# One static row of 320 expert slots in place of iterations of 40

## The chip, the cores and the metric

The kernel runs on one core of one Trainium2 chip. The metric is the device time of one launch in microseconds (us); it is the median of several runs, and lower is better. TensorE (PE), VectorE (DVE), ScalarE (ACT), GpSimd (POOL) and SyncE (SP) run side by side and meet only at semaphores; each of them works through its own instructions in order.

## What is computed

Eight batches of 512 tokens with 128 channels go through a sandwich of three residual layers:

```
x = x + 0.5 * ffn(layernorm(x))      # called F0 below
x = x + mixer(layernorm(x))
x = x + 0.5 * ffn(layernorm(x))      # called F1 below, same weights
```

The ffn is a mixture of experts that is computed densely. A router takes the softmax over 64 experts and keeps the top 8, normalised; every token goes through all 64 experts of 32 hidden channels, weighted with the router's value (mostly zero), and through two shared experts of 256 hidden channels:

```
probs = softmax(xf @ router_w + router_b); tw, ti = top_k(probs, 8); tw = tw / sum(tw)
h = silu(xf @ W1 + B1) @ W2 + B2;  acc = acc + cw[:, None] * h     # for each expert
```

The mixer is a state-space layer: an input projection, a causal convolution with 4 taps, a scan over the 512 tokens with 4 heads of 64 and a state of 128 (computed in 4 tiles of 128 tokens), a gate, an RMS norm and an output projection. A batch's mixer needs its F0, its F1 needs its mixer. Batches are independent of one another.

## The kernel before

**Blocks.** The hidden channels of the ffn are cut into 20 blocks of 128: 4 shared ones and 16 routed ones with four experts each. One block on one batch is `up` (three matmuls of 512 columns, since inputs and weights are split into a high and a low part, L582 to L584), the Silu on ACT (L854), for a routed block the product with its gate on DVE (L1084), and `down` (L596), which adds into one accumulator bank, `acc_ps`. The up results go round in three banks, so `up` waits until the block three back has been read. The downs follow three blocks behind (`LAG`). The gates of a block are the router's weights, spread over partitions: ACT writes them to `weights`, SP stores them in DRAM (`rows_out`, L540, 4 DMAs for each run) and copies them back, each row to 32 partitions (`gate_in`, L553, 4 DMAs for each block), into a ring of four. A run is the 20 blocks of one batch and one layer, F0 or F1. Behind its last down ACT copies the accumulator to `ffn_y` (L845), PE transposes that (L605) and DVE adds it to `x_res` (L1095). `b2q` (L593) is a matmul that opens the accumulator with the second bias.

**Iterations.** The order of the work is written out by hand in slots. An iteration has 40 slots: in slots 0 to 19 the blocks of F0 of batch i+1, in 20 to 39 those of F1 of batch i-1, and beside them the mixer of batch i and the routers of batches i+2 (F0) and i-1 (F1). The table `AT` says in which slot each step of mixer and routers stands. Every engine walks through the slots in order and issues what it has in each. There are eleven iterations, from -2 to 8. The first has no blocks, the next two have one run each, iterations 1 to 6 have two, and the last two one each. Iterations 2 to 5 are a hardware loop, the rest is unrolled; in the loop the counts that semaphores are compared with lie in registers.

**Mixer.** It uses four more banks, a to d, in an order that is fixed by `USES`: a step that writes a bank waits until the one before has been read. In slots counted from the mixer's first: `xnT` (transposes of the normalised batch, bank a) in 2, `dt` in 6, the fills (projections) in 6 to 17, softplus in 12 and 13, `sums`, `seg` and `decays` in 17 to 19, and for each of four tiles t, at 4t behind: `pre` and `tok` (20), `main` (23), `yT` (26), `out` (28, L707, bank a, read by DVE in L1022).

**ACT's tables.** Silu and the exponentials lie in different tables, and ACT loads a table (1.28 us) to change. `exps` (L754 to L766) does both the router's exponential and the softplus of the mixer between two loads, `decays` (L770 to L780) has two loads of its own.

**Before the slots.** `prepare_phase` is a block of its own with a barrier behind it. It loads all arrays in the layout of the reference, with many short rows, and transposes the mixer's weights and the biases on PE. `x_res` is loaded with one DMA for all batches.

Of the kernel before, what the change touches and what calls it, by code (L numbers as in the profile page):

```python
# [14 lines left out]
TOKENS = BATCHES * SEQ  # L15
TILES = TOKENS // P
# [9 lines left out]
GATE_DMAS = EPB  # L26
RING = 5
UP_BANKS = 3
GATE_RING = 4
LAG = 3  # L30
# [9 lines left out]

ORDER = [("shared", ROUTED + e) for e in range(SHARED)] + [("routed", e) for e in range(ROUTED)]


class Signal:

    def __init__(self, sem, credit):
        self.sem, self.credit = sem, credit

    def at(self, n):
        return n + (1 + self.credit)


def done(signal, n):

    return signal.sem, signal.at(n)


class Signals:  # L60


    def __init__(self, nc, ctx, phase, names, credits=()):
        self.all = {}
        for name in names:
            self.all[name] = Signal(ctx.enter_context(nc.semaphore(f"{phase}_{name}")), 0)
        for name, credit in dict(credits).items():
            self.all[name] = Signal(ctx.enter_context(nc.semaphore(f"{phase}_{name}")), credit)

    def __getitem__(self, name):  # L70
        return self.all[name]

    def give_credits(self, eng):
        for s in self.all.values():
            if s.credit:
                eng.sem_inc(s.sem, s.credit)
# [10 lines left out]
def prepare_phase(nc, m, a):  # L90
    with ExitStack() as ctx:
        def sb(name, shape, dt=F32):
            return ctx.enter_context(nc.sbuf_tensor(f"prep_{name}", shape, dt))

        w1_raw = m.w1_raw
        col_rows = sb("col_rows", [N_COLS, P])
        row_vals = sb("row_vals", [1, N_ROWS])
        sb2_rows = sb("sb2_rows", [ES, D])
        win = sb("win", [P, 2 + CB, D])
        win_dt = sb("win_dt", [NH, D])  # L100
        wout_raw = sb("wout_raw", [P, DI])
        ps = ctx.enter_context(nc.psum_tensor("prep_ps", [P, 8, 512], F32))
        s = Signals(nc, ctx, "prep", [
            "x_in", "small_in", "win_in", "zeroed", "consts", "b2q_zeroed", "b2q_in",
            "cols_ps", "cols", "rows_ps", "rows", "exp_a", "sb2_ps", "z_ps", "z_hi",
            "chan_ps", "chan_hi", "wout_ps"])

        with nc.Block() as block:
            @block.sync
            def _(sp):  # L110
                sp.dma_start(win[:, :, :], a["W_in"][0:(2 + CB) * P, :].rearrange("(b p) d -> p b d", p=P)
                             ).then_inc(s["win_in"].sem, 16)
                sp.dma_start(win_dt[:, :], a["W_in"][(2 + CB) * P:, :]).then_inc(s["win_in"].sem, 16)
                sp.dma_start(m.x[:, :].rearrange("p (t d) -> p t d", d=D),
                             a["u"].rearrange("b (t p) d -> p (b t) d", p=P)).then_inc(s["x_in"].sem, 16)

                def vals_in(lo, hi, src):
                    sp.dma_start(row_vals[0:1, lo:hi], src.rearrange("(a n) -> a n", a=1)
                                  ).then_inc(s["small_in"].sem, 16)

                vals_in(0, E, a["router_b"])
                vals_in(E, E + NH, a["dt_bias"])
                vals_in(E + NH, E + 2 * NH, a["A_log"])
                vals_in(E + 2 * NH, N_ROWS, a["D_param"])
                sp.dma_start(sb2_rows[:, :], a["sb2"]).then_inc(s["small_in"].sem, 16)
                sp.dma_start(w1_raw[:, 0:ROUTED * P].rearrange("p (e h) -> p e h", h=HE),
                              a["w1"].rearrange("e d h -> d e h")).then_inc(m.w1_in, 16)
                sp.dma_start(w1_raw[:, ROUTED * P:].rearrange("p (e h) -> p e h", h=HS),
                              a["sw1"].rearrange("e d h -> d e h")).then_inc(m.w1_in, 16)
                sp.dma_start(m.w2[:, 0:ROUTED * P].rearrange("p (b d) -> p b d", d=D),  # L130
                             a["w2"].rearrange("e h d -> (e h) d").rearrange("(b p) d -> p b d", p=P)
                             ).then_inc(m.w2_in, 16)
                sp.dma_start(m.w2[:, ROUTED * P:].rearrange("p (b d) -> p b d", d=D),
                             a["sw2"].rearrange("e h d -> (e h) d").rearrange("(b p) d -> p b d", p=P)
                             ).then_inc(m.w2_in, 16)

                sp.wait_ge(s["x_in"].sem, 16)
                sp.wait_ge(s["b2q_in"].sem, 64)

            @block.scalar  # L140
            def _(act):
                act.dma_start(m.conv_w[:, :, :], a["conv_w"].rearrange("(b p) o k -> p b (o k)", p=P)
                              ).then_inc(s["small_in"].sem, 16)
                act.dma_start(m.router_w[:, :], a["router_w"]).then_inc(s["small_in"].sem, 16)

                def rows_in(lo, hi, src):
                    act.dma_start(col_rows[lo:hi, :], src).then_inc(s["small_in"].sem, 16)

                rows_in(0, ROUTED, a["b1"].rearrange("(b e) h -> b (e h)", e=EPB))
                rows_in(ROUTED, BLOCKS, a["sb1"].rearrange("e (b h) -> (e b) h", h=P))  # L150
                rows_in(BLOCKS, BLOCKS + CB, a["conv_b"].rearrange("(b p) -> b p", p=P))
# [12 lines left out]
                act.wait_ge(s["rows_ps"].sem, 1)
                nc.scalar.activation(m.rows[:, :], ps[:, 1, 0:N_ROWS], ACT.Copy).then_inc(s["rows"].sem, 1)
# [71 lines left out]

# [1014 lines left out]
```

## Time and profile before

| what | value |
|---|---|
| median of 3 runs | 818.11 us (816.52 to 819.85) |
| the profiled execution's own time | 815.43 us |
| its span, first to last instruction | 813.7 us |
| mean granted clock of TensorE | 0.982 |
| busy: PE / DVE / ACT / POOL | 749.5 / 454.3 / 419.1 / 216.8 us |
| share of the chain that ended last | PE 78%, SP's queue 6%, DVE 4%, ACT 3% |
| DMA | 77.16 MB, 95 GB/s |

The profile page cuts the span in 40 slices. PE is at 9 tenths or more in nearly all of them; the exceptions are the first two slices, one near 130 us and several at the end. Table loads on ACT are 39 (11 + 11 in `exps`, 8 + 8 in `decays`, 1 before).

### The profile page before, as it was taken

How to read it: one execution, taken by the hardware profiler on the slowest of the kernel's cores; microseconds unless marked ns; L12 is line 12 of the kernel's file. 1: busy time of each engine (PE TensorE's matmuls, PEld its weight loads, DVE VectorE, ACT ScalarE, POOL GpSimd, SP SyncE). 2: the span in 40 equal slices, each digit the busy share in tenths (PEclk: the TensorE clock that was granted, in tenths of full speed). 3: DMA queues.
4: the chain of work that ended last, by engine and by line, in shares of the span. 5: the costliest groups of instructions: out<-in, count | busy, mean ns of one | idle time of the engine just before them, and what ended most of it. 6: DMA issues, size and time to landing. Idle time of an engine off the chain costs nothing.

```text
span 813.7 us, 11865 instructions
## 1 busy us (share of the span) xinstructions
PE 749.5 (92%) x3102; PEld 494.6 (61%) x3102; DVE 454.3 (56%) x1221; ACT 419.1 (52%) x712; POOL 216.8 (27%) x368
## 2 busy tenths in 40 slices
PE   1397997899999999999999999999999999799796
PEld 1363665666767666666767666666766666567452
DVE  0434556675666556574656656574646557737323
ACT  1453583476444844476444844476445843654432
POOL 1302026214420352114320352024310432432200
PEclk9999999999999999999999999999999999799799
DMA  8143430332433234332434244332434242024043
GB/s 217 52 126 82 115 99 8 91 94 70 123 103 104 66 110 124 92 100 68 124 96 109 59 121 122 85 100 69 122 89 122 54 126 83 13 68 135 25 124 103
DMA packets 61695, 77.16 MB, mean 95 GB/s; under 512 B 18424, under 2 KB 26328, under 8 KB 61656
## 3 DMA queue, kind: packets, MB, share of 16 engines
q1 hardware_dynamic: 60660, 76.49, 34.4%
q8 instruction: 16, 0.26, 0.1%
q10 hardware_dynamic: 868, 0.19, 0.1%
q14 instruction: 23, 0.19, 0.1%
q0 software_dynamic: 128, 0.03, 0.0%
HBM read 72.44 MB, written 4.19 MB: 94 GB/s over the span
## 4 chain that ended last, share of the span: by engine, by line
PE 78%; SPq 6%; DVE 4%; ACT 3%; issue 3%; POOL 2%; DMA 2%; DVEq 0%; POOLq 0%; ACTq 0%
PE acc_ps L596 29%; PE up_ps L582 8%; PE up_ps L583 8%; PE up_ps L584 8%; SPq L553 6%; PE d_ps L726 3%; PE c_ps L681 2%; PE c_ps L627 2%; PE acc_ps L593 2%; PE b_ps L605 2%; PE a_ps L707 2%; PE c_ps L605 1%; DMA gates<-gate_rows 1%; PE d_ps L721 1%; PE c_ps L690 1%
## 5 line engine op out<-in xcount | busy, mean ns | idle before, releaser
L596 PE MATMUL acc_ps<-hidden,w 128*128 128x512 f32 x640 | 329.1, 597 | 3.6 <-DVE hidden L1084 3.5
L1084 DVE TENSOR_TENSOR hidden<-up_ps,gates 128x512 f32<-128x512 f32 x256 | 176.2, 690 | 260.5 <-ACT up_ps L854 203.1
L854 ACT ACTIVATE up_ps<-up_ps,cols 128x512 f32<-128x512 f32 x256 | 168.8, 662 | 255.8 <-PE up_ps L584 255.6
L582 PE MATMUL up_ps<-xn_hi,w_hi 128*128 128x512 f32 x320 | 238.7, 746 | 2.1 <-POOL xn_lo L1144 0.8
L596 PEld LDWEIGHTS acc_ps<-hidden,w 128*128 128x128 f32 x640 | 110.4, 190 | 37.0 <-DVE hidden L1084 11.3
L583 PE MATMUL up_ps<-xn_lo,w_hi 128*128 128x512 f32 x320 | 128.5, 401 | 0.0
L584 PE MATMUL up_ps<-xn_hi,w_lo 128*128 128x512 f32 x320 | 128.1, 400 | 0.0
L582 PEld LDWEIGHTS up_ps<-xn_hi,w_hi 128*128 128x128 f32 x320 | 61.8, 193 | 87.0 <-issue 53.2
L583 PEld LDWEIGHTS up_ps<-xn_lo,w_hi 128*128 128x128 f32 x320 | 62.0, 194 | 63.5 <-issue 62.1
L584 PEld LDWEIGHTS up_ps<-xn_hi,w_lo 128*128 128x128 f32 x320 | 61.3, 191 | 14.8
L854 ACT ACTIVATE hidden<-up_ps,cols 128x512 f32<-128x512 f32 x64 | 43.8, 688 | 32.6 <-PE up_ps L584 30.8
L1124 POOL TENSOR_TENSOR logits_sb<-logits_sb,peak 128x256 f32<-128x256 f32 (+1 forms) x11 | 8.9, 810 | 174.1 <-DVE peak L914 174.1
L1153 POOL TENSOR_TENSOR seg_rhs<-dA,upto 128x512 f32<-128x512 f32 x32 | 32.3, 1042 | 59.4 <-DVE dA L964 59.4
L1167 POOL TENSOR_TENSOR dx_after<-tok,dt_after 128x256 f32<-128x256 f32 x24 | 15.1, 627 | 102.8 <-ACT tok L827 102.8
L726 PEld LDWEIGHTS d_ps<-dx,mix 128*128 128x128 f32 x256 | 33.4, 193 | 7.0 <-issue 5.4
L1034 DVE SCALAR_TENSOR_TENSOR gate_chan<-a_ps,conv_w,gate_chan 128x511 f32<-128x511 f32 (+2 forms) x48 | 35.7, 744 | 2.2 <-ACT gate_chan L814 1.6
L726 PE MATMUL d_ps<-dx,mix 128*128 128x64 f32 x256 | 32.9, 272 | 3.5 <-DVE mix L1000 3.2
L1170 POOL TENSOR_TENSOR dx<-tok,dt 128x256 f32<-128x256 f32 x32 | 21.8, 680 | 30.9 <-ACT tok L827 30.9
L1186 POOL TENSOR_SCALAR mean_sq<-sum_sq 128x1 f32<-128x1 f32 x32 | 6.3, 197 | 81.8 <-ACT square L834 81.6
L1000 DVE TENSOR_TENSOR mix<-seg,cb_mask 128x512 f32<-128x512 f32 x32 | 25.7, 804 | 1.1
L1144 POOL TENSOR_TENSOR xn_lo<-r_xT,xn_hi 128x512 fp32r<-128x512 f32 x16 | 20.7, 1292 | 10.5 <-ACT xn_hi L792 10.5
L827 ACT ACTIVATE tok<-c_ps 128x512 f32<-128x512 f32 x32 | 18.9, 591 | 8.6 <-PE c_ps L691 8.6
(183 smaller groups left out, 1077.7 us busy)
## 6 DMA issues: line engine op xcount, KB each, us to landing
gates<-gate_rows SPq DMA_DIRECT2D x1024, 64.0 KB, 2.0
gate_rows<-weights SPq DMA_DIRECT2D x64, 32.0 KB, 1.7
out_x<-x_res SPq DMA_DIRECT2D x8, 256.0 KB, 2.6
prep_win<-in_W_in SPq DMA_DIRECT2D x1, 384.0 KB
hidden<-in_sw SPq DMA_DIRECT2D x1, 256.0 KB, 8.9
w<-in_sw SPq DMA_DIRECT2D x1, 256.0 KB, 6.6
prep_wout_raw<-in_W_out ACTq DMA_DIRECT2D x1, 128.0 KB
b2q<-in_b POOLq DMA_DIRECT2D x4, 8.0 KB, 5.0
```

Of the source, the lines that this page charges most:

```text
L553: sp.dma_start(gates[q * HE:(q + 1) * HE, slot, :], m.gate_rows[side, q, j:j + 1, :].to_broadcast([HE, SEQ])).then_inc(s[f"gate_in{slot}"] ...
L582: nc.tensor.matmul(o, wh, xn_hi[:, side, :], start=True, stop=False)
L583: nc.tensor.matmul(o, wh, xn_lo[:, side, :], start=False, stop=False)
L584: nc.tensor.matmul(o, wl, xn_hi[:, side, :], start=False, stop=True).then_inc(s["up_ready"].sem, 1)
L596: nc.tensor.matmul(acc_ps[:, :], m.w2[:, j * P:(j + 1) * P], hidden[:, n % RING, :], start=False, stop=k == BLOCKS - 1).then_inc(s["down_d ...
L605: last = nc.tensor.transpose(o[:, t * P:(t + 1) * P], tile, m.ident[:, :])
L726: last = nc.tensor.matmul(d_ps[:, h * HD:(h + 1) * HD], mix[:, t % 2, h, :], dx[:, t % 2, h * HD:(h + 1) * HD], start=True, stop=True)
L854: nc.scalar.activation(o if routed(it, n) else hidden[:, n % RING, :], o, ACT.Silu, bias=m.cols[:, j:j + 1]).then_inc(s["silu_done"].sem, 1)
L1000: nc.vector.tensor_tensor(mix[:, t % 2, :, :], seg[:, t, :, :], cb_mask[:, t % 2, :].unsqueeze(1).to_broadcast([P, NH, P]), ALU.mult).then ...
L1034: nc.vector.scalar_tensor_tensor(chan[:, f - 2, back:], ps[:, 0:SEQ - back], m.conv_w[:, f - 2, TAPS - 1 - back:TAPS - back], chan[:, f - ...
L1084: nc.vector.tensor_tensor(hidden[:, n % RING, :], up_ps[k % UP_BANKS][:, :], gates[:, slot, :], ALU.mult).then_inc(s["gated"].sem, 1)
L1153: nc.gpsimd.tensor_tensor(seg_rhs[:, t, :, :], dA[:, t, :].unsqueeze(2).to_broadcast([P, NH, P]), m.upto[:, :].unsqueeze(1).to_broadcast([ ...
```

## The change

All blocks stand in one row of 320 slots, and each engine's program is one Python loop over the slots -20 to 335, unrolled in full. Sixteen runs follow one another without a gap: F0 of batches 0 to 4, then F1 of 0, F1 of 1, F0 of 5, F1 of 2, F0 of 6, F0 of 7, and F1 of 3 to 7. The mixer of batch b has its slot 0 at slot 30 + 30 b. A router stands at fixed distances ahead of its run (`RT`): statistics 17 slots ahead, `xnT` 13, logits 11, exponential 9, `cwT` 3. Each router is done by itself (before, an iteration did two at once) and uses bank b alone. There is no hardware loop, and every wait is on a constant.

Besides:
- the downs of a run's block 0 stand one slot later, beside those of block 1, and `b2q` stands behind block 4
- the router's exponential and the mixer's softplus stand apart, each with table loads of its own
- `hidden` has a ring of 6 in place of 5
- the host packs the arrays so that each is one DMA with long rows; batch 0 is loaded first, then w1 of the shared blocks; w1 is split into its high and low part in five chunks, by ACT and by DVE or POOL; the mixer's weights are split beside run 0
- nothing stands ahead of the slots: there is no block with a barrier

```
-SLOTS = 2 * BLOCKS
-TAIL = LAG + 8
-RING = 5
...
+RUNS = [(0, 0), (0, 1), (0, 2), (0, 3), (0, 4), (1, 0), (1, 1), (0, 5), (1, 2), (0, 6), (0, 7),
+        (1, 3), (1, 4), (1, 5), (1, 6), (1, 7)]
+SLOTS = BLOCKS * len(RUNS)
+SSM_FIRST, SSM_EVERY = 30, 30
+RING = 6
...
+RT = dict(stats=-17, moments=-17, rstd=-16, xn=-15, xnT=-13, logits=-11, peak=-11, shifted=-10, exp=-9,
+          top=-7, rest=-7, top_probs=-6, cwq=-5, cwT=-3, rows_out=0,
+          ffn_y=BLOCKS + LAG, ffn_yT=BLOCKS + LAG + 1, store=BLOCKS + LAG + 5)
...
+MT = dict(stats=-5, moments=-5, rstd=-4, xn=-2, xnT=2, xT_lo=3, dt=6, neg_abs=7, exp=12, softplus=13,
+          time=13, sums=18, taps=[1, 1, 2], conv_silu=4, seg_rhs=[15, 15, 16, 16], seg=[18, 18, 18, 19],
+          decays=18, pre=20, mix=21, main=23, y=23, state_dec=21, yT=26, rms=27, out=28)
...
+WT = dict(hi=[-15, -13, -13, -9, -9], lo=[-14, -12, -12, -8, -8], mixer=9, mixer_lo=10)
+LO_ENGINE = ["dve", "dve", "pool", "dve", "pool"]
...
-            with eng.Fori(first, last + 1) as i:
-                run(Iteration(eng, first, i), Iteration(eng, first, i - 1))
...
+    sp.dma_start(m.x[:, 0, :], a["x"][:, 0, :]).then_inc(s["x0_in"], 16)
+    sp.dma_start(m.w1_raw[:, 0:SHARED * P], a["w1"][:, 0:SHARED * P]).then_inc(s["w1_shared_in"], 16)
+    sp.dma_start(m.w1_raw[:, SHARED * P:], a["w1"][:, SHARED * P:]).then_inc(s["w1_routed_in"], 16)
+    sp.dma_start(m.w2[:, :], a["w2"]).then_inc(s["w2_in"], 16)
+    sp.dma_start(m.x[:, 1, :], a["x"][:, 1, :]).then_inc(s["x1_in"], 16)
+    sp.dma_start(m.win_raw, a["win"]).then_inc(s["win_in"], 16)
+    sp.dma_start(m.x[:, 2:, :], a["x"][:, 2:, :]).then_inc(s["x_in"], 16)
...
+    for n in range(-LEAD, SLOTS + TAIL):
+        if 0 <= n < SLOTS:
+            up(n)
+        for b, rel in mixers_at(n):
+            mixer(b, rel)
+        for r, rel in runs_at(n):
+            router(r, rel)
+        for k in downs_at(n):
+            down(k)
```

**Where the order moves.** First the boundary of two mixers on PE. In the kernel before, in the loop, the mixer's last output matmul (tile 3, `a_ps<-wout,yT`) and the next mixer's `xnT` (`a_ps<-ident,xn`), both in bank a:

```order
820 L707 MATMUL a_ps<-wout,yT 128x128 x2
821 L596 MATMUL acc_ps<-hidden,w 128x512
822 L582 MATMUL up_ps<-xn_hi,w_hi 128x512
823 L583 MATMUL up_ps<-xn_lo,w_hi 128x512
824 L584 MATMUL up_ps<-xn_hi,w_lo 128x512
825 L596 MATMUL acc_ps<-hidden,w 128x512
...
833 L605 MATMUL a_ps<-ident,xn 128x128 x4
```

In the changed kernel, in slot 32 of mixer 0, the output matmul of tile 1 and the `xnT` of mixer 1:

```order
324 L453 MATMUL c_ps<-ident,gate_chan 128x128 x3
325 L454 MATMUL c_ps<-gate_chan 128x128
326 L469 MATMUL a_ps<-wout,yT 128x128 x2
327 L331 MATMUL a_ps<-ident,xn 128x128 x4
328 L363 MATMUL acc_ps<-hidden,w 128x512
```

Two block slots stood between the two; now nothing does.

Second the boundary of two runs on PE, before (in the loop, first slots of an iteration):

```order
507 L605 MATMUL a_ps<-ident,xn 128x128 x4
508 L580 ISA
509 L582 MATMUL up_ps<-xn_hi,w_hi 128x512
510 L583 MATMUL up_ps<-xn_lo,w_hi 128x512
511 L584 MATMUL up_ps<-xn_hi,w_lo 128x512
512 L592 ISA
513 L593 MATMUL acc_ps<-weights,b2q 128x512
514 L596 MATMUL acc_ps<-hidden,w 128x512
```

and after, between runs 0 and 1:

```order
99 L349 MATMUL up_ps<-xn_hi,w_hi 128x512
100 L350 MATMUL up_ps<-xn_lo,w_hi 128x512
101 L351 MATMUL up_ps<-xn_hi,w_lo 128x512
102 L331 MATMUL b_ps<-ident,ffn_y 128x128 x4
103 L363 MATMUL acc_ps<-hidden,w 128x512 x2
```

`b2q` has gone from the front of the run to behind block 4, and the first two downs stand together one slot later.

Third the start on ACT, in the changed kernel:

```order
3 L614 ACT_TABLE_LOAD
4 L605 ACTIVATE w_hi<-gate_chan 128x512 x3
5 L520 ACTIVATE r_xT<-b_ps 128x512
6 L521 ACTIVATE xn_hi<-b_ps 128x512
7 L605 ACTIVATE w_hi<-gate_chan 128x512 x2
8 L526 ACTIVATE probs<-logits 128x256
```

where before stood one split of all of w1 (`w_hi<-hidden`) and a table load between `r_xT` and `probs`:

```order
16 L840 ACTIVATE w_hi<-hidden 128x2560
17 L788 ACTIVATE r_xT<-d_ps 128x512
18 L754 ACT_TABLE_LOAD
19 L758 ACTIVATE probs<-logits_sb 128x256
20 L766 ACT_TABLE_LOAD
21 L792 ACTIVATE xn_hi<-r_xT 128x512
```

The three chunks that need the routed part of w1 now stand ahead of `r_xT`, and `xn_hi` has moved ahead of the exponential.

## Rows read from the trace of the kernel before

**Rows 1.** The page's first part: busy us, share of the span, instructions.

```profile
PE 749.5 (92%) x3102; PEld 494.6 (61%) x3102; DVE 454.3 (56%) x1221; ACT 419.1 (52%) x712; POOL 216.8 (27%) x368
```

**Rows 2.** Busy time by stage: stretch, its length, each engine, clock, DMA share, GB/s.

```profile
0.00:36.70 36.70, 7.61 (x30) 5.84 (x31) 10.74 (x43) 9.45 (x12) 10.06 (x26) 1.00 0.57 145
36.70:148.80 112.10, 98.48 (x388) 63.63 (x387) 59.44 (x156) 54.75 (x91) 27.18 (x45) 0.97 0.32 86
148.80:603.70 454.90, 451.75 (x1935) 302.87 (x1934) 278.00 (x763) 251.92 (x436) 132.91 (x219) 1.00 0.36 99
603.70:813.70 210.00, 191.71 (x756) 122.30 (x754) 106.08 (x259) 103.01 (x174) 46.59 (x80) 0.95 0.30 83
```

**Rows 3.** Chain that ended last, logit matmuls: start us, us, what.

```profile
167.66 1.73 PE c_ps L627 x16
...
258.82 1.73 PE c_ps L627 x16
...
531.95 1.73 PE c_ps L627 x16
```

**Rows 4.** Timeline of PE, blocks alone: start, us, line, out<-in.

```profile
57.67 1.02 PE L596 MATMUL acc_ps<-hidden,w 128*128 128x512 f32 x2
...
59.23 1.02 PE L596 MATMUL acc_ps<-hidden,w 128*128 128x512 f32 x2
```

**Rows 5.** Timeline of all engines in the head, and one stretch by stage.

```profile
2.96 5.01 SPq L118 DMA_DIRECT2D prep_row_vals<-in_router_b  x1
4.74 0.66 PE L198 MATMUL prep_ps<-ident,prep_win 128*128 128x128 f32 x2 [4.74 <-DMA prep_win_dt<-in_W_in]
20.53 0.87 DVE L889 BATCH_NORM_STATS2 r_stats<-x_res 128x6 f32<-128x128 f32 x4 [4.90 <-PEq L108]
25.07 1.09 PE L605 MATMUL d_ps<-ident,r_xn 128*128 128x128 f32 x4 [9.65 <-DVE r_xn L876]
33.46 1.26 POOL L1144 TENSOR_TENSOR xn_lo<-r_xT,xn_hi 128x512 fp32r<-128x512 f32 x1
36.70 0.78 PE L582 MATMUL up_ps<-xn_hi,w_hi 128*128 128x512 f32 x1
40.69 0.47 PE L582 MATMUL up_ps<-xn_hi,w_hi 128*128 128x512 f32 x1
...
6.00:8.00 2.00, 0.65 (x4) 0.24 (x2) 1.12 (x2) 0.62 (x2) 0.00 (x0) 1.00 1.06 312
```

**Rows 6.** SP's queue at run 0, and DMA issues: KB each, us to landing.

```profile
37.71 1.73 SPq L540 DMA_DIRECT2D gate_rows<-weights  x4
40.77 9.58 SPq L553 DMA_DIRECT2D gates<-gate_rows  x21
...
gates<-gate_rows SPq DMA_DIRECT2D x1024, 64.0 KB, 2.0
gate_rows<-weights SPq DMA_DIRECT2D x64, 32.0 KB, 1.7
```

**Rows 7.** Timeline of PE at an iteration's first slots.

```profile
424.82 1.13 PE L593 MATMUL acc_ps<-weights,b2q 128*128 128x512 f32 x2 [0.77 <-ACT ffn_y L845]
```

**Rows 8.** Timeline around the output matmul of one tile.

```profile
484.58 0.61 PE L707 MATMUL a_ps<-wout,yT 128*128 128x128 f32 x4
...
485.03 1.02 PE L596 MATMUL acc_ps<-hidden,w 128*128 128x512 f32 x2
...
485.53 0.34 DVE L1022 SCALAR_TENSOR_TENSOR x_res<-a_ps,inv_rms,x_res 128x128 f32 x1
```

**Rows 9.** ACT's hold at a router's exponential, blocks alone, and a down behind it.

```profile
58.55 1.28 ACT L754 ACT_TABLE_LOAD   x1
...
61.58 1.82 ACT L854 ACTIVATE up_ps<-up_ps,cols 128x512 f32<-128x512 f32 x3
...
63.91 1.02 PE L596 MATMUL acc_ps<-hidden,w 128*128 128x512 f32 x2
```

**Rows 10.** Timeline at the end: the last down is read.

```profile
808.74 0.69 ACT L845 ACTIVATE ffn_y<-acc_ps,half_sb 128x512 f32<-128x512 f32 x1 [5.00 <-PE acc_ps L596]
```

More of the change, by code:

```diff
@@ L37 @@
 TAPS = 4
[L41 to L76, printed above, removed]
@@ L290, in parts @@
-def parts(i):
-    p = {"ssm": 0 <= i < BATCHES, "router0": i + 2 < BATCHES, "router1": i >= 1,
-         "ffn0": 0 <= i + 1 < BATCHES, "ffn1": i >= 1,
-         "first": i == -2}
-    p["router"] = p["router0"] or p["router1"]
-    return p
-def counts(i):
-    p = parts(i)
-    ffns = p["ffn0"] + p["ffn1"]
-    return {"blocks": ffns * BLOCKS, "gates": ffns * ROUTED, "shared": ffns * SHARED, "runs": ffns,
-            "landings": ffns * (ROUTED // GATE_RING) * GATE_DMAS * 16,
-            **{bank: sum(p[part] for _, part in USES[bank]) for bank in USES}}
@@ new lines, in runs_at, with mixers_at, tile_at, block_of @@
+def runs_at(n):
+    return [(r, n - run_start(r)) for r in range(len(RUNS)) if RT["stats"] <= n - run_start(r) <= RT["store"]]
+def mixers_at(n):
+    return [(b, n - anchor(b)) for b in range(BATCHES) if MT["stats"] <= n - anchor(b) <= MT["out"] + 3 * TILE_SLOTS]
+def tile_at(rel, at):
+    t, odd = divmod(rel - at, TILE_SLOTS)
+    return t if not odd and 0 <= t < TPB else None
+def block_of(n):
+    return n % BLOCKS
+def is_routed(n):
+    return block_of(n) >= SHARED
+def nth_routed(n):
+    return n // BLOCKS * ROUTED + block_of(n) - SHARED
@@ new lines @@
+SIGNALS = [
+    "rows_in", "small_in", "w1_shared_in", "w1_routed_in", "w2_in", "win_in", "x0_in", "x1_in", "x_in",
+    "consts", "cwq_zeroed", "w1_hi", "w1_lo_dve", "w1_lo_pool", "win_hi", "win_lo", "a_exp", "a_neg", "half_sb2",
+    "up_ready", "silu_done", "gated", "down_done", "ffn_y", "x_updated", "stored",
+    "rows_out", *[f"gate_in{i}" for i in range(GATE_RING)],
+    *[f"{bank}_{end}" for bank in "abcd" for end in ("ready", "read")],
+    "r_stats", "r_moments", "r_var", "r_rstd", "r_xn", "r_xT", "xn_hi", "xn_lo", "weights",
+    "logits", "peak", "shifted", "probs", "top", "rest", "top_sum", "top_inv", "top_probs", "cwq",
+    "stats", "moments", "var_eps", "rstd", "xn", "xT_hi", "tap0", "tap", "chan",
+    "neg_abs", "exp_na", "ln_u", "u", "u_inv", "u_fix", "ln1p", "dt", "dA", "dt_after",
+    "seg_rhs", "dx", "dx_after", "skip", "cb_mask", "mix", "state", "y_sum", "yg", "state_dec",
+    "sum_sq", "mean_sq", "inv_rms", "mixed"]
@@ L534, in main_phase, with program @@
+def program(nc, arrays, out):
+    with ExitStack() as ctx:
+        m = tensors(nc, ctx)
+        m.gate_rows = nc.dram_tensor("gate_rows", (2, EPB, ROUTED, SEQ), F32, kind="Internal").ap()
+        s = signals(nc, ctx, SIGNALS)
         with nc.Block() as block:
@@ L568, in _ @@
[L568 to L569 removed]
+                sync_program(sp, nc, m, s, arrays, out)
             @block.tensor
             def _(pe):
[L573 to L585 removed]
@@ L1240 @@
[L1240 to L1245 removed]
+                pool_program(pool, nc, m, s)
```

1767 lines of the change are left out of this document (788 added, 979 removed).

## The prediction

> **What bounds the kernel now.** I read the profile from the page inward: busy time per engine, then the same by stage, then single rows. TensorE (PE) is busy for 749.5 of 813.7 us [rows 1], so the question is where the other time lies and whether the busy time can shrink. The table by stage answers the first [rows 2]. In the middle, 148.8 to 603.7 us, PE is busy 451.75 of 454.90 us at full clock: five iterations of 40 blocks, one mixer and two routers each. The head (0 to 36.7) has 7.6 us of PE work in 36.7. The ramp in (36.7 to 148.8) is 112.1 us for two F runs and one mixer, which is one iteration's work, and the ramp out (603.7 to 813.7) is 210.0 us for four F runs and two mixers, two iterations' work. The iteration's length is read from the routers' logit matmuls: from 258.82 to 531.95 there are three of them, (531.95 - 258.82)/3 = 91.04 us [rows 3]. So the kernel is 8 x 91.04 = 728.3 us of saturated PE and 36.7 + 21.1 + 27.9 = 85.7 us of head and ramps (the middle is 0.3 shorter than five times 91.04). ScalarE and VectorE are busy half of the time and bind only locally. A block alone takes 59.23 - 57.67 = 1.56 us of PE [rows 4], so the 320 take 499 of the 728 us and mixers and routers fill the rest.
>
> **The change part by part.**
>
> The single row of slots: PE's matmul work per block, mixer and router stays the same. What changes is that each F run starts in the slot behind the last one, and a mixer lies beside blocks from slot 25 to 280. In slots the ramps are gone: PE always has a block to do. So I price the body at 728.3 us, with the ramps' 21.1 and 27.9 us off, and then put the new stalls in.
>
> The loop and its register counts: iteration 1 is unrolled, 2 to 5 are the loop. The period from 167.66 to 258.82 is 91.16 us, the loop's 91.04 [rows 3]. The difference of 0.1 us runs against the loop costing anything, so I take 0; PE reads its next instructions under its own work, and if that cover were gone it would show here. The Trainium skill, Runtime: NRT & Kernel Launch, section Instruction fetch mechanics, says that a taken branch breaks the sequential prefetch and may stall, and that kernels therefore prefer full unrolling. By that rule the three back-edges would cost something that the change gives back; by the row they cost nothing, and the row decides.
>
> The start: now the first read of a loaded tile is at 4.74 us (384 KB, first in its queue), but statistics begin at 20.53, behind the first block of the program and its barrier [rows 5]. The new program begins them when the first batch (256 KB, first in its queue) is there. Bounded by that row: 4.7 us. Statistics to transposes took 25.07 - 20.53 = 4.54: PE transposes at 9.2 and, 1.1 us later, hands over to ScalarE at 10.3. This holds if ScalarE, which must first split three chunks of w1, has them by then: about 1.8 MB stand ahead of them, at 312 GB/s [rows 5] some 6 us from 2 us on, and 3 x 0.6 us: about 9.9. Transposes to first block took 36.70 - 25.07 = 11.63; of it POOL spent 1.26 on xn_lo right in front of cwq, and xn_lo now comes earlier; a chunk of w1_lo ahead of the shift costs, as an estimate, 0.3 back. First block at 9.2 + 11.63 - 1.26 + 0.3 = 19.9 us. If one of the loads is late by as much as the old router_b issue was held (5.01 us [rows 5]), 24.9; if the batch lands 2 us earlier, 17.9. The cold clock stays: the first nine matmuls took 40.69 - 36.70 = 3.99 us against 9 x 0.23, so 1.9 us more [rows 4, 5].
>
> Run 0 and its gates: all gate copies still stand on SP's queue, four per block at 9.58/21 = 0.456 us: 1.83 us per routed block [rows 6] against PE's 1.56. A whole run costs SP 16 x 1.83 + 1.73 for the rows + 1.7 until they have landed = 32.7 us; PE needs 31.2 for a run's blocks and about 3 for its router, whose logit matmuls alone take 0.87 [rows 3]. So SP keeps up except in run 0, where it starts 4.07 us behind the first block: its last gate lands 4.07 + 29.3 + 2.0 = 35.4 us behind it, and PE alone would want it at about 34 (1.9 + 31.2 and part of a router). I take 1.5 us, bounds 0 and 5. In the last 40 slots the four gates held ahead cover the difference (15 x 0.27 = 4 us).
>
> ffn_y: before, the first down matmul of a run and b2q wait for ScalarE's copy of the accumulator, 0.77 us idle at the iteration's start [rows 7]. The new order puts that down one slot later and b2q behind block 4. I take 8 x 0.77 = 6.2 us off; bounds 0 and 8.
>
> Bank a, at mixers 30 slots apart: slot 32 of a mixer is slot 2 of the next. PE's output matmul of tile 1 and the next mixer's xnT transposes, both into bank a, then stand directly behind one another, where two block slots lay between them. PE waits at the second until VectorE has read the first, and VectorE's read stands behind its gated product. The price is a row: output matmuls from 484.58, PE free at 485.03, VectorE's read from 485.53 to 485.87 [rows 8]. That is 0.85 us of stall plus 0.1 for a signal of its own: 0.95, at seven mixer boundaries 6.7 us. In slot 36 the same happens with fill 2, but twelve dt matmuls stand between: 0.2 each, 1.4. Bounds: 0 if VectorE runs ahead, 2 us each (14) if it runs late. Blocks, downs and gate traffic are queued behind this wait.
>
> ScalarE: router and softplus exponentials no longer share a table, so loads go from 39 to 64, 25 x 1.28 = 32 us more on ScalarE. A router hold is 61.58 - 58.55 = 3.03 us, in slots of blocks alone, and PE's downs across it keep their pace, (63.91 - 59.23)/3 = 1.56 us [rows 4, 9]: three up banks cover it. The cover fails where two holds meet. For odd batches the router's falls on slot 11, the softplus one on slot 12: from up(11) ScalarE needs 0.66 + 0.78 + 3.03 + 0.66 + 3.0 + 0.66, VectorE 0.69, so up(16) may start after 9.5 us, PE would be there after 8.5. Four times 1.0, and an estimated 1 us in all where a router's hold follows the decays (even batches): 5. Bounds: 0, and 24 x 1.0.
>
> The host's packing removes small loads and the prep block's transposes, which lie in the head already counted.
>
> The end: from the end of the last down, 808.7, to 813.7 it is 5.0 us [rows 10], 0.4 of it transposes that are in the body: 4.6, unchanged. The idle between the last downs (0.7 us twice) belonged to the ramp.
>
> Sum: 19.9 + 1.9 + 728.3 + 1.5 - 6.2 + 6.7 + 1.4 + 5.0 + 4.6 = 763.1 us of span. The profiled execution took 815.43 us around its span of 813.7, 1.7 more: 764.8. It lies 2.7 us under the median of the runs shown (818.11), so the sum may be that much low; I say **766 us**.
>
> **The rivals.**
>
> A, the forecast's mechanism with fewer new stalls: body below 728 because VectorE and ScalarE are ahead. Without the bank and table terms: 766 - 13 = 753 and less. For it: the middle has only 3.15 us of PE idle [rows 2].
>
> B, SP paces the stretches without mixers (30 slots at the start, 40 at the end). If SP gains no lead there, four runs cost about 16 x 0.27 + 3.4 = 7.7 us each, 31 at most; I expect 10 to 25: 776 to 790. Against it: the four gates held ahead.
>
> C, the denser mixers: period 30 x 1.56 + the mixer instead of 40 x 1.56. If each of seven boundaries and eight decay stages stalls 2 us, that is 30 us where the sum has 13: 783.
>
> D, the load order holds the start to 25 us or more: 772 and up.
>
> E, slower: ScalarE's holds pass to PE in full, at 16 router and 8 softplus places, 24 x 3.03 = 73 us instead of 5: 834. It turns slower than before once each hold passes on more than (815.4 - 764.8 + 5)/24 = 2.3 us. Against it stands the lone hold, which passed on nothing [rows 9].
>
> F, no net change: PE's work per block and mixer stays, but the ramps' idle comes back inside the body, because a mixer's chain needs the slots it no longer has. That wants 50 us over eight mixers, 6 us each, on top: 816. Nothing in the middle of the trace comes near it.
>
> **How the numbers follow.** Forecast (753 to 775) 0.60, A 0.07, B 0.10, C 0.13, D 0.05, E 0.03, F 0.02. The predicted time is the forecast's. The range of 752 to 786 leaves out the lower part of A, the upper ends of B and C, and E and F: about 2 in 10. Faster by over 0.5% (about 4 us, what a measurement of this kernel can tell from none) is everything but E and F: 0.95; within it 0.02; slower 0.03.
>
> **What would show it.** First up matmul near 19.9 us; the last near 752; PE busy at least 97% between them; no idle of several us at any run's boundary; a mixer's period in the middle of about 74 us (91.04 less ten blocks, 15.6, and half a router, 1.5), plus its stalls; PE idle of about 0.95 us before xnT, released by VectorE's x_res; about 1 us near the double table loads. The forecast is wrong if PE's idle in the body exceeds 25 us, if blocks at either end come at 1.83 us for more than a run, or if the first block starts behind 25 us.

## The result, and the profile after

The changed kernel takes **794.48 us** (median of 4 runs, 792.87 to 795.32), the kernel before 817.32 (816.27 to 819.85) on the same chip. The ratio is 0.9714, 95% interval 0.9685 to 0.9743: 2.9% faster, 23 us. The prediction said 766 and at most 786. The profiled execution has a span of 793.6 us.

The page's first part, as in [rows 1]:

```profile
PE 734.1 (93%) x3088; PEld 489.6 (62%) x3088; DVE 462.8 (58%) x1233; ACT 455.2 (57%) x744; POOL 217.7 (27%) x380
```

Busy time of TensorE by stage, as in [rows 2] (stretch, its length, busy us, clock, DMA share, GB/s): the head, the body cut at the same two times as before, the tail. Then two other cuts: the first 80 us of the body, and one period of two mixers.

```profile
0.00:20.73 20.73, 3.80 (x17) 1.00 0.67 261
...
20.73:148.80 128.07, 125.01 (x490) 1.00 0.41 111
148.80:603.70 454.90, 425.99 (x1863) 0.99 0.31 84
603.70:788.90 185.20, 178.71 (x722) 1.00 0.37 106
788.90:793.60 4.70, 0.63 (x4) 0.96 0.15 56
```

```profile
20.73:100.00 79.27, 78.19 (x282) 1.00 0.46 123
...
333.41:490.39 156.98, 147.16 (x652) 1.00 0.32 87
```

The head shrank from 36.7 to 20.73 us, as forecast. The miss lies in the middle. The same 454.90 us from 148.8 to 603.7, where TensorE had been idle for 3.15 us, now hold 28.9 us of idle. Two mixers and 60 blocks take 157 us, 78.5 for one mixer, where the prediction had 74 plus about 2 of stalls. The whole body, from the first up matmul to the end of the last down, is 788.9 - 20.73 = 768.2 us. The sum had 1.9 + 728.3 + 1.5 - 6.2 + 6.7 + 1.4 + 5.0 = 738.6. So **29.6 us are missing there**; the head has 0.8 more than the sum and the tail 0.1. Two of the prediction's own signs of being wrong are met: TensorE idles 38.5 us in the body, where 25 was the limit, and is busy 95% of it, where 97% was the least.

What TensorE waited for in the changed kernel (line waited for, us in total, times, the longest):

```profile
PE up_ps L349 <- DVE hidden L645: 12.8, 8, 1.8
PE b_ps L331 <- POOL cwq L888: 12.3, 7, 6.3
PE b_ps L331 <- DVE r_xn L669: 10.3, 6, 8.7
PE b_ps L331 <- ACT ffn_y L541: 8.0, 5, 1.8
PE a_ps L331 <- DVEq L808: 6.1, 7, 1.3
PE a_ps L406 <- DVEq L808: 3.9, 7, 0.9
PE b_ps L380 <- ACT xn_hi L521: 2.0, 1, 2.0
PE acc_ps L363 <- DVE hidden L645: 0.6, 1, 0.6
```

`cwq` are the router's gates on their way to transposes, `r_xn` is its normalised input. Of these waits, 6.3 of cwq, 8.7 of r_xn and the 2.0 of xn_hi are the head, and 0.9 of ffn_y the tail. The rest is 12.8 + 6.0 + 1.6 + 7.1 + 6.1 + 3.9 + 0.6 = 38.1 us, which is the body's idle (768.2 - 729.7 = 38.5). The prediction had 13.4 us: 5.0 carried in the old period (8 x 3.15 / 5), and 8.4 of its own terms. That is 25 of the 29.6 us. The other 4.5 us are busy time, 729.7 for 725.2; in part they are a slower clock, for TensorE ran at half clock twice:

```profile
160.00:162.00 2.00, 1.12 (x6) 0.93 0.16 31
162.00:164.00 2.00, 2.00 (x4) 0.50 0.38 135
164.00:166.00 2.00, 2.00 (x9) 0.71 0.03 4
```

The clock goes from its upper level, 2.4 GHz, to 1.2 (the 0.50) behind a stretch in which TensorE had idled, and 2 x (0.07 + 0.50 + 0.29) = 1.7 us of full-speed work are lost; from 556 to 562 the same happens again. The idle in front of these two drops was short, one wait of 0.88 us and one of 0.34. Between 340 and 350 us TensorE is idle for 4.9 us, and the clock stays at 1.00. These rows don't show what decides whether it falls.

**Where two table holds meet** (odd batches). ScalarE's timeline at the second of four such places:

```profile
333.41 1.28 ACT L524 ACT_TABLE_LOAD   x1
...
335.14 1.28 ACT L531 ACT_TABLE_LOAD   x1
336.44 0.66 ACT L513 ACTIVATE up_ps<-up_ps,small 128x512 f32<-128x512 f32 x1
337.12 1.28 ACT L545 ACT_TABLE_LOAD   x1
...
338.90 1.28 ACT L550 ACT_TABLE_LOAD   x1
340.19 0.66 ACT L513 ACTIVATE up_ps<-up_ps,small 128x512 f32<-128x512 f32 x1
```

From 333.41 to 340.19 ScalarE evicts one block. What VectorE then does:

```profile
341.33 0.69 DVE L645 TENSOR_TENSOR hidden<-up_ps,gates 128x512 f32<-128x512 f32 x1 [1.97 <-ACT up_ps L513]
...
342.60 0.16 DVE L721 TENSOR_SCALAR u<-exp_na 128x16 f32<-128x16 f32 x1
...
343.89 0.60 DVE L685 MAX8 top<-probs 128x8 f32<-128x64 f32 x4
...
345.52 0.18 DVE L694 RECIPROCAL top_inv<-top_sum 128x4 f32<-128x4 f32 x1
345.63 0.69 DVE L645 TENSOR_TENSOR hidden<-up_ps,gates 128x512 f32<-128x512 f32 x1
```

and TensorE's three waits:

```profile
342.08 0.50 PE L349 MATMUL up_ps<-xn_hi,w_hi 128*128 128x512 f32 x1 [1.72 <-DVE hidden L645]
...
346.37 0.50 PE L349 MATMUL up_ps<-xn_hi,w_hi 128*128 128x512 f32 x1 [1.75 <-DVE hidden L645]
...
349.46 0.63 PE L331 MATMUL b_ps<-ident,cwq 128*128 128x128 f32 x4 [1.40 <-POOL cwq L888]
```

The first wait is the one that the prediction priced at 1.0. The second is VectorE's backlog: softplus and the router's top-k, both queued behind the two holds, occupy it from 342.60 to 345.63, and the next gate multiply stands behind them. The third is GpSimd's: cwq came behind two seg_rhs of 1.04 us (346.15 to 348.15), which stand ahead of it in the same slot. That is 4.9 us where 1.0 was said, four times; experiments 1 and 11 show that the third wait has a cause of its own.

**One slot ahead of ffn_y** (even batches). ScalarE at the mixer's slot 12, which is slot 2 of a run:

```profile
414.40 1.28 ACT L545 ACT_TABLE_LOAD   x1
...
416.18 1.28 ACT L550 ACT_TABLE_LOAD   x1
417.48 0.69 ACT L541 ACTIVATE ffn_y<-acc_ps,half_sb 128x512 f32<-128x512 f32 x1
```

The softplus hold stands in front of the copy of ffn_y, and TensorE's transposes of it start 1.77 us late. The Trainium skill, ScalarE: Activation LUTs, section What ACT_TABLE_LOAD costs, gives 1283 ns for one load; the rows' 1.28 agree.

### The profile page after: what moved, and what is told of

Same layout as the page of the kernel before. It is cut to its first block, busy times and chain, and to the rows that moved or that the text cites. A ratio compares the mean times of both kernels' runs of the same rounds, so it can differ in the third digit from the quotient of the medians.

```text
span 793.6 us, 10586 instructions
## 1 busy us (share of the span) xinstructions
PE 734.1 (93%) x3088; PEld 489.6 (62%) x3088; DVE 462.8 (58%) x1233; ACT 455.2 (57%) x744; POOL 217.7 (27%) x380
## 4 chain that ended last, share of the span: by engine, by line
PE 69%; ACT 11%; DVE 11%; issue 3%; POOL 2%; DMA 2%; SPq 1%; DVEq 0%; POOLq 0%; ACTq 0%
PE acc_ps L363 26%; PE up_ps L350 7%; PE up_ps L349 7%; PE up_ps L351 7%; DVE hidden L645 3%; PE b_ps L331 3%; ACT up_ps L513 3%; PE d_ps L487 2%; PE b_ps L380 2%; PE c_ps L444 2%; PE acc_ps L367 2%; ACT L531 1%; ACT L524 1%; DVE gate_chan L749 1%; ACT L550 1%
## 5 line engine op out<-in xcount | busy, mean ns | idle before, releaser
L645 DVE TENSOR_TENSOR hidden<-up_ps,gates 128x512 f32<-128x512 f32 x256 | 173.2, 688 | 267.7 <-ACT up_ps L513 229.2
L513 ACT ACTIVATE up_ps<-up_ps,small 128x512 f32<-128x512 f32 x256 | 168.1, 662 | 210.0 <-PE up_ps L351 209.7
L349 PE MATMUL up_ps<-xn_hi,w_hi 128*128 128x512 f32 x320 | 245.5, 767 | 12.9 <-DVE hidden L645 12.8
L351 PEld LDWEIGHTS up_ps<-xn_hi,w_lo 128*128 128x128 f32 x320 | 60.8, 190 | 14.5
L513 ACT ACTIVATE hidden<-up_ps,small 128x512 f32<-128x512 f32 x64 | 44.0, 688 | 40.7 <-PE up_ps L351 39.6
L882 POOL TENSOR_TENSOR probs<-probs,rest 128x256 f32<-128x256 f32 x16 | 11.7, 731 | 111.2 <-DVE rest L690 111.2
L749 DVE SCALAR_TENSOR_TENSOR gate_chan<-a_ps,small,gate_chan 128x511 f32<-128x511 f32 (+2 forms) x48 | 35.7, 744 | 2.7 <-ACT gate_chan L580 2.0
L899 POOL TENSOR_TENSOR seg_rhs<-dA,upto 128x512 f32<-128x512 f32 x32 | 32.5, 1043 | 0.0
L580 ACT ACTIVATE gate_chan<-a_ps,small 128x512 f32<-128x512 f32 x16 | 12.5, 778 | 21.5 <-PE a_ps L408 21.5
L861 POOL TENSOR_SCALAR r_var<-r_moments 128x4 f32<-128x4 f32 x16 | 3.1, 194 | 75.0 <-DVE r_moments L664 74.6
```

The source lines that it names most:

```text
L349: nc.tensor.matmul(o, wh, m.xn_hi[:, r % 2, :], start=True, stop=False)
L351: nc.tensor.matmul(o, wl, m.xn_hi[:, r % 2, :], start=False, stop=True).then_inc(s["up_ready"], 1)
L513: nc.scalar.activation(o if is_routed(n) else m.hidden[:, n % RING, :], o, ACT.Silu, bias=m.small[:, C_B1 + block_of(n):C_B1 + block_of(n) ...
L645: nc.vector.tensor_tensor(m.hidden[:, n % RING, :], m.up_ps[n % UP_BANKS][:, :], m.gates[:, g % GATE_RING, :], ALU.mult).then_inc(s["gated ...
L749: nc.vector.scalar_tensor_tensor(m.chan[:, f - 2, back:], m.bank[bank][:, 0:SEQ - back], m.conv_w[:, f - 2, TAPS - 1 - back:TAPS - back], ...
L899: nc.gpsimd.tensor_tensor(m.seg_rhs[:, t, :, :], m.dA[:, t, :].unsqueeze(2).to_broadcast([P, NH, P]), m.upto[:, :].unsqueeze(1).to_broadca ...
```

## The experiments

The comparison is with the changed kernel's 794.48 us. The numbers in brackets are the ratio to the kernel before in the same group of runs, with its 95% interval; for the change as made it was 0.9714. The kernel before had medians of 817.3 to 819.2 in the different groups of runs, so a difference of 2 us between groups carries no weight, and I read the traces for it. Two theories stand against each other: that the missing time comes from *where* particular steps fall (holds H, ffn_y Y, bank a B), or that it comes from the mixer's density as such (R).

**1. Softplus three slots earlier, odd batches alone.**

```
+def early(b):
+    return 3 if b % 2 else 0
...
-        if rel == MT["exp"]:
+        if rel == MT["exp"] - early(b):
```

(and the same for `softplus` and `time` on VectorE).

> The softplus group of the four odd batches (table load, exp, ln, table load and the VectorE steps that follow) moves three slots forward, from slot 12 to slot 9 of its mixer, so that two slots lie between it and the router's exponential; nothing else moves. Theory H (the two ScalarE table holds that stand back to back are what the prediction undersized): the trace of the changed kernel shows 5.3 to 5.6 us of stall at each of the four meetings, so about 20 to 22 us go, 794.5 -> about 774. Rival R (the idle there comes from the mixer being spread over 30 slots instead of 40, whatever the order of the loads): within 3 us of 794.5, the idle reappears some slots away.

Measured: 788.89 us, 5.6 less, ratio to the kernel before 0.9617 (0.9586 to 0.9647). Its waits:

```profile
PE b_ps L335 <- POOL cwq L892: 12.1, 6, 6.3
...
PE a_ps L410 <- DVEq L812: 8.8, 11, 1.2
...
PE up_ps L353 <- DVE hidden L649: 1.5, 4, 0.4
```

The waits behind the gate multiply fall from 12.8 to 1.5 us, so H named their cause. The gain is a quarter of what it expected: 4.9 us come back in front of bank a's channel matmul (3.9 to 8.8), which in slot 11 now finds VectorE late, cwq's wait does not move (12.3 to 12.1), so it was not the meeting of the two holds that caused it, and there are three stretches at half clock instead of two.

**2. The same for the even batches alone** (`return 0 if b % 2 else 3`).

> The same edit for the four even batches alone: softplus goes from slot 12 to slot 9, so it no longer stands one slot ahead of the copy of ffn_y. Theory Y (the hold delays ffn_y, and TensorE's transposes of it wait): 1.9 us at each of four places goes, 7.5 us in all, 794.5 -> about 787. Rival R: the wait moves to ffn_y's other predecessors (the last down matmul), and 2 us or less are saved. Theory H says nothing of these four: the router's hold is nine slots off.

Measured: 794.50 us, no difference in the median; the ratio would allow 3 us less, but the intervals overlap (0.9678, 0.9641 to 0.9715). Yet the wait is gone: ffn_y 8.0 to 0.9 us. In front of r_xn stand 4.0 us more (10.3 to 14.3), and around 500 us the trace shows this:

```profile
498.00:501.00 3.00, 1.82 (x9) 0.93 0.26 40
501.00:504.00 3.00, 1.73 (x6) 0.50 0.49 135
504.00:507.00 3.00, 3.00 (x10) 0.50 0.18 44
507.00:510.00 3.00, 3.00 (x7) 0.50 0.35 87
510.00:513.00 3.00, 3.00 (x8) 0.87 0.60 148
```

Behind the waits of an odd mixer the clock is at half for some 9 us, and up to 3 x (0.07 + 3 x 0.50 + 0.13) = 5.1 us of full-speed work go. Over the whole body TensorE idles 36.1 us for 38.5 before the edit, and is busy 732.0 for 729.7. So more than half of the 7 us of removed waits came back as another wait, and the slower clock took the rest.

**3. Bank a: the two coinciding steps a slot later.**

```
-FILL_AT = [16, 17, 6, 9, 11, 13]
+FILL_AT = [16, 17, 7, 9, 11, 13]
...
-MT = dict(stats=-5, moments=-5, rstd=-4, xn=-2, xnT=2, xT_lo=3, dt=6, ...
+MT = dict(stats=-5, moments=-5, rstd=-4, xn=-2, xnT=3, xT_lo=4, dt=6, ...
```

> The mixer's first transpose goes from slot 2 to 3 (its second eviction from 3 to 4) and the channel matmul that shares bank a from slot 6 to 7: each then stands a slot behind the output matmul of the mixer before, in the same bank, instead of in the same slot. Theory B: the trace shows about 7.7 us at the first place and 7.3 at the second over seven mixers; most of both go, 12 to 15 us, 794.5 -> about 781. Rival R (the output matmul's reader on VectorE is late anyway, because the queue ahead of it is full): half or less, 787 or more.

Measured: 783.12 us, 11.4 less (0.9543, 0.9511 to 0.9574). Both bank a waits (6.1 and 3.9) are gone from the list, one stretch at half clock is left of two. B holds, though at the low end: the list had 10.0 us of bank a waits where the expectation reckoned with 15.0, and in the trace idle falls by only 5.7 us (small waits grew elsewhere) and busy time by 5.2.

**4. The first mixer in slot 31** (`SSM_FIRST, SSM_EVERY = 31, 30`).

> One number: the first mixer starts in slot 31 instead of 30, with all other mixers 30 slots apart as before. Order inside a mixer and density are unchanged; only its place against the 20-slot runs moves: the odd softplus stands two slots behind the router's exponential, the even one behind ffn_y instead of ahead of it. Theory H and Y together: most of 22 + 7.5 us go, less one slot's worth at the transition to the last run (nothing): about 768 to 772. Theory H alone with the two holds still partly queued (two slots are about 3.1 us, a hold is 3.03): half of the 22, 783. Rival R (density): 794 within 3.

Measured: 816.74 us, **22 us more** (0.9969, 0.9950 to 0.9989). No theory had that sign. Its waits:

```profile
PE b_ps L331 <- DVE r_xn L669: 25.6, 6, 8.7
PE b_ps L331 <- POOL cwq L888: 10.6, 6, 6.3
PE a_ps L331 <- DVEq L808: 9.2, 7, 2.3
PE d_ps L487 <- DVE mix L784: 8.9, 5, 2.1
```

The two old groups went as H and Y said (gate multiply 0.9, ffn_y 0.9, the latter the tail's), and three new ones came: r_xn (16.9 behind the head's 8.7), the first transposes, mix. One of the r_xn places, the wait and then stretches of 2 us:

```profile
602.49 1.09 PE L331 MATMUL b_ps<-ident,r_xn 128*128 128x128 f32 x4 [4.11 <-DVE r_xn L669]
...
598.00:600.00 2.00, 0.38 (x4) 1.00 0.11 35
600.00:602.00 2.00, 0.00 (x0) 0.70 0.62 125
602.00:604.00 2.00, 1.51 (x5) 0.50 0.04 12
604.00:606.00 2.00, 2.00 (x4) 0.50 0.53 145
606.00:608.00 2.00, 2.00 (x7) 0.59 0.52 112
```

4.1 us of idle, then half clock, which takes up to another 2 x (0.50 + 0.50 + 0.41) = 2.8 us: the wait costs some 7. There are seven stretches at half clock in the body, four behind r_xn and three behind the mixer's first transposes. Of the 22 us more, 7.4 are idle (45.9 for 38.5) and 15.0 are busy time (744.7 for 729.7). At this place VectorE had stood idle for 2.65 us behind ScalarE's softplus hold and then worked almost without a gap from 594.98 us until r_xn was done. The Trainium skill, TensorE: Matmul & The Clock Gate, Part 1, says that the gate sets the clock by how busy the array has been; at this place the rows agree, with 4.1 us of idle ahead of the 0.50.

**5. The price of a lone hold.** Two table loads more in slot 25 of each mixer:

```
+        if rel == 25:
+            nc.scalar.preload_act_table(ACT.Exp)
+            nc.scalar.preload_act_table(ACT.Silu)
```

> Two more ScalarE table loads, one behind the other and used by nothing, in slot 25 of each mixer, where no other hold stands within five slots: 8 holds of about 2.6 us (two of 1.28). This prices a lone hold. The prediction took 0.2 to 1 us for one (and 1 for a pair that meets): 794.5 -> 796 to 802. Rival E (a hold passes to TensorE in full): 8 x 2.6 = 21 us more, 815. If the lone hold is nearly free, the 5.4 us at the odd batches is a matter of two holds together or of what is queued behind them.

Measured: 795.91 us (0.9713, 0.9678 to 0.9749), 1.4 more in the median and none by the ratio, while ScalarE is busy 474.6 us instead of 455.2. (For the even batches the router's hold stands four slots ahead, not five.) Eight holds, 19.4 us of ScalarE, for next to nothing: rival E is out, and so is every account that prices table loads by their number alone.

**6. The three edits together** (softplus three slots earlier for all, and edit 3).

> The three edits together: softplus three slots earlier for all batches, the mixer's first transpose a slot later, the channel matmul in bank a a slot later. If the causes are separate: 794.5 - 5.6 (odd) - 0 (even) - 11.4 (bank) = 777.5; if the clock drop that took back the even batches' gain (about 4 us in the trace) goes with it: 773. If they share their cover: 783, no better than the bank edit alone.

Measured: **768.01 us**, 26.5 less (0.9381, 0.9347 to 0.9414). That is below all three expectations: the whole is more than its parts' 17.0. TensorE's clock does not fall in its body once.

**7. Softplus for all batches, bank a as it was**, the fourth corner of that square.

> Softplus three slots earlier for all eight batches, bank a left alone: the fourth corner of the square of the two edits. Slot by slot the partial kernels show 1.7 us saved per odd batch and 1.3 to 2.0 per even one, 12 to 15 in all, though they measured 5.6 and 0. Theory K (the slots add, and stretches at half clock took the rest back): 780 to 783, and 785 to 789 if a stretch at half clock falls in it again. If the two edits really save only 5.6 together: 789, with no stretch at half clock in the trace.

Measured: 782.49 us, 12.0 less (0.9581, 0.9548 to 0.9615), as theory K had it. The profiled executions, in us (body: from the first up matmul to the last down; the last column adds up 2 us stretches, each by how far its granted clock lies below 1.00):

| kernel | span | body busy | body idle | lost to the clock |
|---|---|---|---|---|
| change as made | 793.6 | 729.7 | 38.5 | 3.4 |
| 1, softplus, odd | 788.4 | 730.5 | 32.5 | 5.1 |
| 2, softplus, even | 793.5 | 732.0 | 36.1 | 8.5 |
| 7, softplus, all | 780.7 | 726.9 | 28.4 | 1.7 |
| 3, bank a | 782.7 | 724.5 | 32.8 | 1.7 |
| 6, softplus, all, and bank a | 765.8 | 721.8 | 18.6 | 0.0 |

The clock explains why 5.6 and 0 add up to 12.0. The spans of the two halves fall by 5.3 together and that of the whole by 12.9; the halves lose 1.7 and 5.1 more to the clock than the change as made, the whole 1.7 less, 8.5 in all. It does not explain why 12.0 and 11.4 become 26.5 (10.9 and 12.9 become 27.8 by the spans): in the last column each edit saves 1.7 and both 3.4, nothing on top. In the trace the extra is idle time, 19.9 saved where the two have 5.7 and 10.1; 2.5 of it is in front of r_xn, a wait that edit 7 alone lengthened by 2.9, edit 3 alone by 1.5 and both together by 1.9. In the medians it is 3.1 us, little more than what groups of runs differ by.

**8. Slot 31 with the earlier softplus.**

> The first mixer in slot 31 (which cost 22 us) with softplus three slots earlier for all batches. In the trace of the slot-31 kernel TensorE stands 4.6 us in front of the router's transposes, four times on the even batches, because VectorE came to r_xn 3 us late behind a gate multiply that waited for ScalarE's softplus hold, and the granted clock then falls to half for some 6 us. Theory H (the hold, through the queues behind it): those waits and the clock drops go, 816.7 -> 790 or less. Rival P (the phase itself: r_xn behind the convolution taps in VectorE's queue): 808 or more.

Measured: 818.68 us (0.9986, 0.9964 to 1.0008), no gain. The waits are those of the profiled execution, which took 810.58 us, the fastest of the ten. r_xn's wait goes from 25.6 to 18.8 us, and bank a's channel matmul takes over, 1.5 to 9.8; mix stays at 8.8. P had the number. The wait in front of r_xn, 4.1 us at each of four places, is 2.3 to 2.5 now, so the softplus hold had made somewhat under half of it.

**9. Slot 31, VectorE doing r_xn ahead of the mixer's steps of its slot.**

```
+        for r, rel in runs_at(n):
+            if rel == RT["xn"]:
+                router(r, rel)
         for b, rel in mixers_at(n):
             norm(b, rel)
             mixer(b, rel)
         for r, rel in runs_at(n):
-            router(r, rel)
+            if rel != RT["xn"]:
+                router(r, rel)
```

> The first mixer in slot 31, softplus left where it is, but VectorE takes the router's r_xn ahead of the mixer's work of the same slot (it stood behind the convolution taps). Theory Q (order in VectorE's queue decides): one to two taps of 0.74 us less ahead of r_xn at each of 16 runs, TensorE's wait of 4.6 us falls by about 1.5 to 2.2, 816.7 -> 805 to 810. Theory H (the hold decides): the same 1.5 us at most, 814 or more, since the gate multiply in front of both waits for ScalarE.

Measured: 816.14 us (0.9968, 0.9949 to 0.9986); r_xn's wait 24.7 for 25.6. The order within the slot is not it.

**10. Slot 31 with all three edits.**

> The first mixer in slot 31, with the earlier softplus and the two bank a edits. The trace of slot 31 with the earlier softplus has 9.2 us in front of the mixer's first transposes and 9.8 in front of the bank a channel matmuls, behind the router's table loads of slot 11 that hold back the state and output steps in slots 12 and 13; it also has six stretches at half clock. Theory: the two waits shrink by half to all, and the stretches at half clock with them: 785 to 800. If the phase is bad for a third reason (VectorE's r_xn, 10 us): 800 to 810.

Measured: 798.60 us (0.9776, 0.9740 to 0.9811), 20 less than with softplus alone. The first transposes' wait goes from 9.2 to 2.2, bank a's channel matmul from 9.8 to 6.6; r_xn (18.7) and mix (8.8) stay. But the bank a edits bring 14.5 in slot 30 too (782.5 to 768.0), and between this kernel and the same edits in slot 30 there remain 30.6 us, 19.0 of idle (37.6 for 18.6) and 11.6 of busy time (733.4 for 721.8). So bank a is not what makes slot 31 dear. The largest waits left are r_xn and mix, and there are four stretches at half clock; what besides the softplus hold makes VectorE late with these two is not settled.

**11. GpSimd takes cwq ahead of seg_rhs**, on top of the three edits (the same rearrangement as in 9, on GpSimd and with `RT["cwq"]`).

> The three edits together (768.0), and on GpSimd the router's cwq stands ahead of the mixer's seg_rhs of the same slot. In the trace of the three edits together TensorE stands 1.4 us in front of the cwq transposes on each of the four odd batches, and two seg_rhs of 1.04 us had gone ahead of cwq. Theory G (that order is the last wait there): 4 x 1.4 = 5.6 us less, 762 to 763; seg_rhs, 0.9 us later, is wanted three slots on. Rival (it was late from VectorE's rest as well, or seg_rhs becomes late in turn): 766 or more.

Measured: 764.82 us, 3.2 less (0.9364, 0.9331 to 0.9396). cwq's wait is 6.8, of which the head has 6.3, so the order was the cause. Of the 5.6 expected, 0.9 came back as a new wait at the decay sums (L440). The body's idle falls by 4.5 us, and its busy time is 1.4 longer, which accounts for the rest in the trace; why it is longer is open, and it is within what two medians can differ by.

**12. And the channel matmul of slot 11 in slot 12** (`FILL_AT = [16, 17, 7, 9, 12, 13]`).

> The kernel before this one in the list, and the channel matmul of slot 11 (bank a) moves to slot 12. It waited 1.2 us on the odd batches for VectorE's read of the output matmul of slot 10, a wait that came with the earlier softplus. Separate causes: 4.7 us less than the kernel before it, 757 to 759. If the taps that follow it only move into VectorE's busy slots 13 and 14: no change or slower.

Measured: **757.51 us** (5 runs, 757.08 to 759.25; 0.9279, 0.9250 to 0.9308), 7.3 less, more than the 4.7 expected. The bank a wait (4.7) is gone; 1.9 us in front of the up matmuls and 0.8 in front of r_xn's transposes went with it, 2.6 came back at the decay sums, and busy time is 2.1 us less. Its body at last looks like the middle of the kernel before:

```profile
100.00:400.00 300.00, 296.61 (x1322) 1.00 0.33 90
400.00:700.00 300.00, 297.72 (x1316) 1.00 0.35 96
```

99% busy, at full clock. This is the fastest kernel of the study, 37 us below the change as made.

## Why the prediction was wrong

The step that failed is the pricing of what falls together in one slot. Of the 25 us of idle that the sum lacked, 8.8 lie at the meetings of ScalarE's holds (4.0 said, 12.8 measured), 6.0 in front of cwq (not in the sum), 8.3 at ffn_y (7.1 stand there, where the sum took 6.2 off the 5.0 it carried in) and 2.5 at bank a in slot 36; small ones in both directions are the rest.

**Direction and frame: right.** The ramps' idle went. First up matmul 20.73 us (said 19.9; ScalarE's first w_hi waited until 7.03 for the rows' load, and the logit matmuls for xn_hi). Run 0's gates: 1.08 us of idle in all from 20.73 to 100 (1.5). The tail: 4.7 (4.6). The last up matmuls come at one block per 1.56 us, not at SP's 1.83, so rival B fell, as did D, which wanted 25 us. SP's pace reached TensorE only at the last down: VectorE waited 1.01 us for its gates, TensorE 0.58 behind it. The loop's cost of nothing can't be told from these runs. The last two up matmuls, and the last down:

```profile
781.40 0.80 PE L349 MATMUL up_ps<-xn_hi,w_hi 128*128 128x512 f32 x1
...
782.96 0.80 PE L349 MATMUL up_ps<-xn_hi,w_hi 128*128 128x512 f32 x1
...
787.77 1.12 PE L363 MATMUL acc_ps<-hidden,w 128*128 128x512 f32 x2 [0.58 <-DVE hidden L645]
```

**Bank a, slot 32: right.** 6.7 us said, 6.1 measured, released by VectorE as said. [rows 8] was the right price.

**Bank a, slot 36: mis-sized.** 1.4 said, 3.9 measured. The twelve dt matmuls did stand between, but VectorE's read came later than in [rows 8]: at one of the seven places 2.2 us behind the start of the output matmul (398.12, the read at 400.36) where the row had 0.95.

**ffn_y: the term failed.** -6.2 us said. b2q waits no longer, but at the even batches the transposes of ffn_y wait instead, 7.1 us. The prediction looked at which TensorE instruction reads ffn_y, and not at what had come to stand in front of ffn_y on ScalarE: softplus of the even batches, one slot ahead. Nothing was saved; experiment 2 removes that wait. The term was also too large by itself, for the middle of the kernel before has only this wait in its 3.15 us of idle:

```profile
PE acc_ps L593 <- ACT ffn_y L845: 3.1, 4, 0.8
```

Over eight periods that is 5.0 us, and 6.2 were taken off.

**ScalarE's holds: the main step that failed.** "Four times 1.0" for the odd batches; measured are 12.8 us behind the gate multiply. The arithmetic followed ScalarE up to the first late block and stopped. It did not follow what had queued behind the holds on VectorE (3.03 us of softplus and top-k), with a second TensorE wait behind it. Its upper bound of 24 covered it; the value taken was the lower one, by the nearest row [rows 9], a hold among blocks alone. Experiment 5 shows that row to be right for a hold in a quiet slot. Experiments 1 and 7 show that it says nothing of one with work queued behind it: with softplus moved three slots ahead, 1.5 and 1.6 us are left of the 12.8. The prediction's other 1 us, for even batches behind the decays, does not show in the list.

**cwq: a term at nothing.** In slot 15 of an odd mixer GpSimd has two seg_rhs ahead of the router's cwq, and TensorE waits 6.0 us for it. The prediction did not look at GpSimd's order there. Experiment 1 leaves this wait as it was; experiment 11, which turns the order round, takes it from 12.2 to 6.8, of which 6.3 are the head.

**The clock: not in the sum.** Only the cold start was priced. Two stretches at half clock took 3.4 us here, and in experiments 2 and 4 far more.

**The rivals.** C came nearest with 783, but its place was wrong: no wait stands at a decay stage. F wanted 6 us over each mixer and was dismissed with the words that nothing in the middle comes near it; the body got 3.7 for each (29.6/8). Its mechanism, that a mixer needs the slots it no longer has, is not what happened: the same 30 slots carry the mixer at 99% busy in experiment 12. What lacked was not room but the right neighbours. The middle of the kernel before could not show this, for there each step of the mixer always met the same step of a router; the change gave it two new phases, one for even and one for odd batches.

## What to carry to other kernels

When a schedule's period changes against another's, list for each phase what falls into the same slot on every engine, and follow each queue until it has caught up, not until its first late instruction. Price a hold by what is queued behind it: two table loads in a quiet slot cost next to nothing, and the softplus hold, moved three slots with none of its loads saved, takes the waits behind the gate multiply from 12.8 to 1.5 us. Where a removed wait brings no time, look at the granted clock before giving up the cause; test the edits together as well as one by one.

## What the runs showed that I had not expected

- Eight added holds, 19.4 us more of ScalarE's time, moved the kernel's median by 1.4 us and its ratio not at all.
- A wait can cost far more than its length: 4.1 us of idle in experiment 4 cost some 7. In experiment 2, 4.0 of 7.1 us of removed waits came back elsewhere and stretches at half clock took what was left; the same edit inside experiment 7 paid.
- One slot of phase is worth 22 us (794.5 against 816.7), and 31 with the other edits in (768.0 against 798.6). Two thirds of the first difference is busy time, with seven stretches at half clock for two; why VectorE is late there is settled only in part.
